# The first norm of an eight-core attention and convolution kernel: another order of its steps on all engines

## What was changed

The diff acts on all engines in the first 30 us, and changes the two norms' epsilon.

- Loads: x comes as one transfer for each tile, but for the first tile, which stays in two halves. The weights' third and fourth tile come in one transfer.
- Epsilon is a fifth column of the statistics, set once by GpSimd. The matmul that added it is gone, in both norms.
- TensorE: 9 warm-up matmuls instead of 12 at the start, and 2, 6, 2, 2, 1, 1, 1 instead of 2, 3, 2, 2, 2, 2, 1 beside the norm. The first mean waits for six of the constants, not for all. Products, means and variances stand in another order. In the last tile the keys and values go ahead of the queries. The next queries' tiles are spread otherwise between the scores for the maxima.
- ScalarE: the order of high parts and weights is another, and both copies of the first queries are made here. The copy on VectorE (line 1272) is gone.
- VectorE: the low part of the first tile and the statistics, means and variances stand in another order. It makes the low part of the last tile's second half, which GpSimd made before.

The diff, cut to its core:

```diff
-    WARM_FIRST, WARM_BESIDE_NORM = 12, (2, 3, 2, 2, 2, 2, 1)
+    WARM_FIRST, WARM_BESIDE_NORM = 9, (2, 6, 2, 2, 1, 1, 1)
...
-        eps_part = sb("eps_part", [P, 2 * PARTS])
...
+                self.stats = sb(name + "_stats", [P, CT, PARTS + 1, 3])
...
-        head = [("tile", 1, c) for c in range(2)] + [("max", 0, n) for n in range(3)]
-        head += [("tile", 1, c) for c in range(2, CT)]
-        head += [("max", 0, n) for n in range(3, 6)] + [("tile", 2, 0), ("max", 0, 6), ("max", 0, 7), ("tile", 2, 1)]
+        head = [("tile", 1, 0)] + [("max", 0, n) for n in range(3)]
+        head += [("tile", 1, 1), ("max", 0, 3), ("tile", 1, 2), ("max", 0, 4), ("max", 0, 5), ("tile", 1, 3)]
+        head += [("max", 0, 6), ("max", 0, 7), ("tile", 2, 0), ("tile", 2, 1)]
...
+                sp.dma_start(x1[:, c, :].rearrange("p (o n) -> p o n", o=1),
+                             x[0:1, c * P:(c + 1) * P].rearrange("o p h w -> p o (h w)")).then_inc(x_loaded[c], 16)
...
+            def load_weights(h):
+                tiles = slice(h, h + 1 if h < CT - 2 else CT)
+                sp.dma_start(kvq_raw[:, tiles, :], kvq_w[:, tiles, :]).then_inc(kvq_loaded[h], 16)
...
-            load_x(0)
+            load_first_x(0)
+            load_first_x(1)
             load_x(1)
             load_weights(0)
             load_x(2)
             load_weights(1)
             load_x(3)
             load_weights(2)
-            load_weights(3)
             sp.dma_start(wq_raw, query_w).then_inc(wq_loaded, 16)
...
-            pool.memset(eps_part[:], EPS * N / PARTS).then_inc(consts_ready, 1)
+            for norm in (n1, n2):
+                pool.memset(norm.stats[:, :, PARTS, 2:3], EPS * N).then_inc(consts_ready, 1)
...
-            centre(n1, 3, centred[3])
             inverse_deviation(n1, 3)
             centred_low(n1, 2, centred[2])
-            centred_low(n1, 3, centred[3])
...
-            spread(n1, 0)
-            centred_high(n1, 0)
-            for c in range(1, CT):
+            for c in range(CT - 1):
                 spread(n1, c)
-                if c < CT - 1:
-                    first_weights_high(c - 1)
-                centred_high(n1, c, (0,))
-                if c == CT - 1:
-                    first_weights_high(c - 1)
-                centred_high(n1, c, (1,))
+                centred_high(n1, c)
+                first_weights_high(c)
+            spread(n1, CT - 1)
+            centred_high(n1, CT - 1, (0,))
             first_weights_high(CT - 1)
-
+            centred_high(n1, CT - 1, (1,))
+
+            act.wait_ge(kv_made, 1)
+            hi(ka[0:KD, half(0)], kv_bank[0][0:KD, :], k_hi)
             act.wait_ge(ring_made, made["queries", 0])
-            first_queries_high(0, slice(0, KD))
-            for j in range(HALVES):
-                act.wait_ge(kv_made, j + 1)
-                hi(ka[0:KD, half(j)], kv_bank[j][0:KD, :], k_hi)
-            act.wait_ge(n1.low_pool, CT)
+            for rows in (slice(0, KD), slice(KD, P)):
+                first_queries_high(0, rows)
+            act.wait_ge(kv_made, 2)
+            hi(ka[0:KD, half(1)], kv_bank[1][0:KD, :], k_hi)
+            act.wait_ge(n1.low_pool, CT - 1)
...
+            def variance_within(norm, c, bank):
+
+                pe.wait_ge(norm.stat_done, (c + 1) * HALVES)
+                pe.matmul(bank[:, 0:PARTS + 1], avg_var[:], norm.stats[:, c, :, 2], start=True, stop=False)
...
-                        pe.wait_ge(q0_hi, 2 * s + 1)
-                    if s == 0:
-                        pe.wait_ge(q0_copied, 1)
+                        pe.wait_ge(q0_hi, 2 * s + 2)
...
-                pe.wait_ge(n1.low_pool, c + 1)
+                if c < CT - 1:
+                    pe.wait_ge(n1.low_pool, c + 1)
+                else:
+                    pe.wait_ge(n1.low_dve, CT + 1)
...
+                pe.matmul(kv_bank[0], kvqh[:, c, 0:P], xh[:, c, half(0)], start=False, stop=False)
                 pe.matmul(q0_bank, kvqh[:, c, P:2 * P], xh[:, c, half(0)], start=False, stop=False)
-                pe.matmul(kv_bank[0], kvqh[:, c, 0:P], xh[:, c, half(0)], start=False, stop=False)
...
+                pe.matmul(kv_bank[0], kvql[:, c, 0:P], xh[:, c, half(0)], start=False, stop=True).then_inc(kv_made, 1)
                 pe.matmul(q0_bank, kvql[:, c, P:2 * P], xh[:, c, half(0)], start=False, stop=True).then_inc(ring_made, 1)
-                pe.matmul(kv_bank[0], kvql[:, c, 0:P], xh[:, c, half(0)], start=False, stop=True).then_inc(kv_made, 1)
...
-            pe.wait_ge(consts_ready, 9)
+            pe.wait_ge(consts_ready, 6)
             pe.wait_ge(avg_ready, 2)
             first_mean(0)
-            warm_up(WARM_BESIDE_NORM[0], st_bank[3])
+            warm_beside_norm(0)
             first_variance(0)
-            warm_up(WARM_BESIDE_NORM[1], st_bank[3])
+            warm_beside_norm(1)
             pe.wait_ge(n1.stat_done, 3)
-            warm_up(WARM_BESIDE_NORM[2], st_bank[3])
+            warm_beside_norm(2)
             first_mean(1)
-            warm_up(WARM_BESIDE_NORM[3], st_bank[3])
+            pe.wait_ge(consts_ready, 10)
+            pe.wait_ge(kvq_loaded[0], 16)
+            warm_beside_norm(3)
+            high_products(0)
             first_variance(1)
-            warm_up(WARM_BESIDE_NORM[4], st_bank[3])
-            high_products(0)
             low_pixel_products(0)
             second_half_low_pixels(0)
+            low_weight_products(0)
             pe.wait_ge(n1.stat_done, 5)
-            warm_up(WARM_BESIDE_NORM[5], st_bank[3])
+            warm_beside_norm(4)
             first_mean(2)
-            low_weight_products(0)
+            warm_beside_norm(5)
+            high_products(1)
             first_variance(2)
-            high_products(1)
-            pe.wait_ge(n1.stat_done, 7)
-            warm_up(WARM_BESIDE_NORM[6], st_bank[3])
-            first_mean(3)
             low_pixel_products(1)
             second_half_low_pixels(1)
+            pe.wait_ge(n1.stat_done, 7)
+            warm_beside_norm(6)
+            first_mean(3)
+            low_weight_products(1)
             first_variance(3)
-            low_weight_products(1)
             high_products(2)
...
+            def variance(norm, c, bank):
+                dve.wait_ge(norm.var_made, c + 1)
+                dve.tensor_reduce(norm.vsum[:, c:c + 1], bank[:, 0:PARTS + 1], AX.X, ALU.add).then_inc(norm.vsum_done, 1)
...
-            tile_statistics(0)
-            mean_and_spread(n1, 0, ob[:, 0, :])
+            half_statistics(0, 0)
+            half_statistics(0, 1)
+            first_mean(0)
+            first_variance(0)
+            centred_low(n1, 0)
             half_statistics(1, 0)
-            variance(n1, 0, ob[:, 1, :])
             half_statistics(1, 1)
-            centred_low(n1, 0)
-            mean_and_spread(n1, 1, ob[:, 0, :])
+            first_mean(1)
+            first_weights_low(0)
             half_statistics(2, 0)
-            variance(n1, 1, ob[:, 1, :])
+            first_variance(1)
             half_statistics(2, 1)
-            first_weights_low(0)
-            mean_and_spread(n1, 2, ob[:, 0, :])
-            tile_statistics(3)
-            variance(n1, 2, ob[:, 1, :])
             centred_low(n1, 1)
-            mean_and_spread(n1, 3, ob[:, 0, :])
+            first_mean(2)
+            half_statistics(3, 0)
+            first_variance(2)
+            half_statistics(3, 1)
             first_weights_low(1)
-            variance(n1, 3, ob[:, 1, :])
+            first_mean(3)
             centred_low(n1, 2)
+            first_variance(3)
             first_weights_low(2)
             centred_low(n1, 3)
             first_weights_low(3)
-
-            dve.wait_ge(q0_hi, 1)
-            dve.tensor_copy(qa[KD:P, 0, 0, :], qa[0:KD, 0, 0, :].bitcast(F32)).then_inc(q0_copied, 1)
+            centred_low(n1, 3, 1)
+
             dve.wait_ge(k_hi, 1)
             lo(ka[KD:P, half(0)], kv_bank[0][0:KD, :], ka[0:KD, half(0)], k_lo)
             for n in range(FIRST_MAXIMA):
```

More of the change, by code:

```diff
@@ L148, in build_program @@
         last_bank = [st_bank[2], st_bank[3], ob[:, 0, :], ob[:, 1, :]]
-        x_loaded = [[sem(f"x{c}{j}_loaded") for j in range(HALVES)] for c in range(CT)]
-        kvq_loaded, wq_loaded = [sem(f"kvq{c}_loaded") for c in range(CT)], sem("wq_loaded")
+        first_x_loaded, x_loaded = [sem(f"x0{j}_loaded") for j in range(HALVES)], [sem(f"x{c}_loaded") for c in range(CT)]
+        kvq_loaded, wq_loaded = [sem(f"kvq{h}_loaded") for h in range(CT - 1)], sem("wq_loaded")
         last_loaded, core_loaded = sem("last_loaded"), sem("core_loaded")
@@ L157, in build_program, with __init__ @@
         class Norm:
-            def __init__(self, name, batches):
-                self.batches = [slice(*b) for b in batches]
-                self.stats = sb(name + "_stats", [P, CT, PARTS, 3])
+            def __init__(self, name):
+                self.stats = sb(name + "_stats", [P, CT, PARTS + 1, 3])
```

(96 more changed lines are left out.)

15 lines of the change are left out of this document (7 added, 8 removed).

## The program it belongs to

```python
def _gn(v, G=32, eps=1e-5):              # group norm, 16 channels a group
    g = v.reshape(B_, G, C_ // G, H_, W_)
    m = mean(g, axis=(2, 3, 4)); s = var(g, axis=(2, 3, 4))
    return ((g - m) / sqrt(s + eps)).reshape(v.shape)

# layer 0: attention, 8 heads of 64; keys and values are shared by the heads
q = einsum('bnd,hkd->bnhk', gn(x), query_proj)
k = einsum('bmd,dk->bmk', gn(x), key_proj); v = einsum('bmd,dv->bmv', gn(x), value_proj)
o = softmax(q @ k) @ v
x = x + einsum('bnhv,dhv->bnd', o, out_proj)
# layer 1: convolution, a Tucker form (first factor, 3x3 core, last factor)
x = x + conv3x3(_gn(x), weight) + bias
```

## Baseline

| what | value |
| --- | --- |
| time, median of 2 runs | 290.28 us (289.28 to 291.29) |
| profiled execution, its own time | 291.44 us |
| its span, on core 1, the slowest | 289.5 us (cores: 285.3 to 289.5) |
| PE busy | 279.7 us (97%) |
| PEld busy | 227.8 us (79%) |
| DVE busy | 209.9 us (73%) |
| ACT busy | 171.5 us (59%) |
| POOL busy | 163.6 us (57%) |
| span from 0 to 24.5 us | the first norm with its key, value and first query products |
| span from 24.5 to 38 us | maxima and queries ahead of the attention, and its first steps |

### Its profile

The page is one execution under the profiler, slowest core; times in us unless marked ns, Lnnn a source line. Parts: engine busy times, 40 slices in busy tenths (PEclk is TensorE's granted clock), DMA queues, the critical chain, the costliest instruction groups (busy, mean ns, idle before and its releaser), DMA issues.

```text
span 289.5 us, 3744 instructions; the slowest of 8 cores (285.3 to 289.5 us)
## 1 busy us (share of the span) xinstructions
PE 279.7 (97%) x1241; PEld 227.8 (79%) x1241; DVE 209.9 (73%) x329; ACT 171.5 (59%) x213; POOL 163.6 (57%) x145
## 2 busy tenths in 40 slices
PE   7899989999999999999999999999999999999994
PEld 6687768888788788788888887888888886777893
DVE  2667899998858868876896799678755959684053
ACT  3456577867667657685775777665544896134001
POOL 6658367787965475763767475294343699141001
PEclk9899999999999999999999999999999999999999
DMA  6940220052031205022210500321000000000034
GB/s 145 314 166 2 55 56 2 3 127 55 1 89 41 55 1 129 3 54 64 65 57 2 127 8 15 68 61 21 0 1 18 3 18 0 0 2 0 0 148 145
DMA packets 15811, 15.35 MB, mean 53 GB/s; under 512 B 8112, under 2 KB 9648, under 8 KB 15792
## 3 DMA queue, kind: packets, MB, share of 16 engines
q1 hardware_dynamic: 15520, 14.85, 20.8%
q10 hardware_dynamic: 272, 0.26, 0.3%
HBM read 7.41 MB, written 2.13 MB: 33 GB/s over the span
## 4 chain that ended last, share of the span: by engine, by line
PE 83%; DVE 9%; DMA 4%; issue 1%; ACT 1%; SPq 0%; DVEq 0%
PE ring L822 10%; PE st L840 9%; PE st L833 9%; PE ob L859 9%; PE ob L855 9%; PE ob L856 9%; PE ring L284 4%; PE ring L285 4%; PE ring L286 4%; DVE pl L1150 2%; DMA x<-x 2%; DVE nmax L1222 2%; PE st L1135 1%; DMA qb<-nmax 1%; PE st L1142 1%; PE st L1136 1%
## 5 line engine op out<-in xcount | busy, mean ns | idle before, releaser
L547 POOL TENSOR_TENSOR pl<-pf,ph 128x512 fp32r<-128x512 f32 x64 | 86.4, 1353 | 67.8 <-ACT ph L692 66.8
L1222 DVE TENSOR_REDUCE nmax<-ring 128x1 f32<-128x512 f32 x120 | 80.2, 683 | 18.3 <-PE ring L822 17.1
L692 ACT ACTIVATE ph<-st 128x1024 fp32r<-128x1024 f32 x64 | 65.7, 1026 | 35.3 <-PE ob L859 35.1
L689 ACT ACTIVATE pf<-st 128x1024 f32<-128x1024 f32 x64 | 65.8, 1028 | 19.9 <-PE st L840 12.9
L1150 DVE TENSOR_TENSOR pl<-pf,ph 128x512 fp32r<-128x512 f32 x64 | 68.8, 1078 | 0.6 <-issue 0.5
L840 PE MATMUL st<-qb,kb 65*128 65x512 f32 x128 | 51.0, 398 | 0.2 <-DMA qb<-nmax 0.2
L859 PE MATMUL ob<-pl,v 128*128 128x512 f32 x128 | 50.6, 395 | 0.4 <-DVE pl L1150 0.4
L833 PE MATMUL st<-qa,ka 128*128 128x512 f32 x128 | 51.0, 399 | 0.0
L855 PE MATMUL ob<-ph,v 128*128 128x512 f32 x128 | 50.6, 395 | 0.0
L856 PE MATMUL ob<-ph,v 128*128 128x512 f32 x128 | 50.2, 392 | 0.0
L822 PE MATMUL ring<-ka,qa 128*128 128x512 f32 x120 | 49.0, 411 | 1.1 <-DVE nmax L1222 1.1
(11 more groups left out here) (229 smaller groups left out, 391.3 us busy)
## 6 DMA issues: line engine op xcount, KB each, us to landing
qa<-qs SPq DMA_DIRECT2D x28, 128.0 KB, 2.7
x<-x SPq DMA_DIRECT2D x8, 256.0 KB, 6.6
qb<-qs SPq DMA_DIRECT2D x14, 128.0 KB, 2.5
rbc<-bounce SPq DMA_DIRECT2D x14, 128.0 KB, 3.4
out<-x SPq DMA_DIRECT2D x7, 256.0 KB, 2.3
wo_raw<-out_w SPq DMA_DIRECT2D x4, 256.0 KB, 3.6
wo_raw<-query_w SPq DMA_DIRECT2D x1, 768.0 KB, 10.3
core_raw<-core_w SPq DMA_DIRECT2D x1, 576.0 KB, 11.1
```

The lines of the kernel that those rows point to most:

```text
L547: pool.tensor_tensor(pl[:, g % 2, cols], pf[:, g % 2, cols], ph[:, g % 2, cols].bitcast(F32), ALU.subtract).then_inc(low_pool, 1)
L689: act.activation(pf[:, g % 2, :], scores, ACT.Exp).then_inc(exp_full, 1)
L692: act.activation(ph[:, g % 2, :], scores, ACT.Exp).then_inc(exp_hi, 1)
L1222: dve.tensor_reduce(nmax2[:, t, j:j + 1], ring_bank(item), AX.X, ALU.max, negate=True).then_inc(max_read, 1)
```

## Timing with the edit

The edit saved 0.79% of the run time.

The changed kernel takes 288.28 us (median of 15 executions, 286.67 upwards), the kernel before 290.47 us beside it. The ratio is 0.9921, 95% interval [0.9892, 0.9950]: faster by 0.8%, some 2.3 us. Executions with a disturbed die are left out of all comparisons; the profiled execution of one experiment was such a one, so its times are used and its profile only where the text names it.

The account below looks back on a forecast made before the run. Small tile-to-tile steps were taken to bound the kernel up to 24.5 us, then busy TensorE to 38; 0.7 + 1.0 + 0.6 = 2.3, taken as 2.0, plus clock 1.2: 290.3 - 2.0 - 1.2 gives 287.1 us, range 284.6 to 289.6.

Parts of the forecast that it names:

- The epsilon matmuls are worth 0.2 us each and mostly hidden.: Matmuls that add epsilon: removing them was put at 0.2 us each, mostly hidden, and not counted in the sum.
- Three fewer warm-ups free 0.7 us at the first mean.: First mean's matmul, run at 6.31 us behind warm-ups though its statistics ended at 5.4: about 0.7 us freed.
- The first tile's low part of 1.85 us on VectorE, moved away, returns about 1 us.: Low part ahead of the second mean: moved before the second tile's statistics, into a wait for x, about 1 us.
- The copy on VectorE gone, ScalarE's step taken on: 0.6 us.: Behind the last tile: the 1.23 us copy goes, ScalarE takes on a 0.6 us step; scores begin 0.6 us earlier.
- 24.5 to 38 us can only begin earlier.: Stretch with TensorE busy 13.33 of 13.50 us: little to squeeze, it can only begin earlier.
- The clock, a third of 3.7 us.: Slowest core at granted clock 0.60 from 12.5 to 16.4 us; denser TensorE may spare that: about 1.2 of 3.7 us.
- The other side, 292 us through later x and a low clock on more cores.: Whole tiles of x land later, three times about 0.7 us, and fewer warm-ups lower more cores' clock: 292 us.

## Afterwards

### Why the prediction was right in its number and wrong in its parts

The prediction said 287.1 us, range 284.6 to 289.6, and within 2%. Measured were 288.28 us, or 2.3 us off the kernel before where 3.2 were forecast. The main cause is one that it had written off: the separate epsilon matmul. With the eight of them put back into the changed kernel, its time is again that of the kernel before (ratio 1.003, interval 0.998 to 1.007), and the span of the median core of the eight goes from 284.4 to 286.4 us. The rest of the change, without the column, thus brings nothing. The column alone, added to the kernel before, brings the median core 1.4 us and the slowest core no time that can be told from noise. So the column is worth 1.4 to 2.0 us on a typical core, and the new order adds at most 0.6 us to it, and only where the column is. Read from the steps that it touches, it is 0.88 us in the second norm and 0.56 to 0.90 in the first. The 2.0 may hold some chance: in its profiled execution three of eight cores had a slow stretch at the first mean, against one, and among the cores without one the median spans differ by 1.5.

- **"The epsilon matmuls are worth 0.2 us each and mostly hidden."** This is the step that failed. The size was right (0.22 us of TensorE's queue each), "hidden" was wrong. The small matmul that finishes a tile's variance stands in TensorE's queue behind that slot and a fixed row of products, and its input is ready before its turn comes. So the rest of the tile's chain (deviation, high weights, products) moves by the whole slot, once a tile: 0.90 us in the first norm of the changed kernel, 0.88 in the second. The prediction looked for the change's effect only in the first 38 us, though the diff named both norms.
- **Three fewer warm-ups free 0.7 us at the first mean.** They did at that point: the first mean is read at 6.53 us instead of 7.13 on the median core. By the second mean it was gone (10.33 against 10.01). With x in halves again the second mean stood at 9.90 and the median core spanned 0.46 us less, so x as whole tiles cost 0.4 to 0.5 us, where the prediction had put 0.3 for it. What took the rest of the 0.7 us is not shown. The nine warm-ups may have cost the slowest core besides; see the clock below.
- **The first tile's low part of 1.85 us on VectorE, moved away, returns about 1 us.** Nothing on a typical core. There VectorE's low part took 0.74 us before and takes 0.74 changed; the 1.85 us were of the slowest core. VectorE and GpSimd started their low parts within 0.1 us of each other, and on two of eight cores VectorE was the one that had to wait. On such a core it delays the second mean by about 1.1 us, and on three of the six such cores of the old order a fall of the clock followed. So this term and that of the clock were both read from one core on which both had happened, and then counted on the typical core too. The Trainium skill, "SBUF — State Buffer", section "Who interferes with whom", says that a VectorE instruction with two inputs in SBUF contends with a GpSimd instruction that reads SBUF, and that the order of issue decides who is blocked; by that rule, the traces agree (0.74 and 1.8 us with VectorE ahead, 1.7 to 1.85 and 1.27 otherwise).
- **The copy on VectorE gone, ScalarE's step taken on: 0.6 us.** About right in size: with all steps behind the last tile put back (that copy, queries ahead of keys, the last low part on GpSimd, the old order between the maxima) the first maxima began 0.48 us later and the median core spanned 0.41 us more. The copy was not priced apart from the others. And they pay only beside the column: with the epsilon matmuls back, putting these steps back too cost the median core 0.19 us (286.56 against 286.37). One place in the attention differs by 0.30 us between these two kernels, for a reason that is open, and that is more than the whole 0.19.
- **24.5 to 38 us can only begin earlier.** Right: from the first maxima to the first exponential it is 9.2 us before and 9.5 changed; the 1.04 us won at its start had become 0.81 at its end.
- **The clock, a third of 3.7 us.** The dip went, the size was not there. Of the kernel before, 67 of 384 core spans had a mean granted clock of 0.994 or less; of the changed one 3 of 120. But the slowest core stood 1.9 to 2.3 us above the median core before and still stands 1.8 above it, a gain of 0.1 to 0.6 us and not 1.2. In place of the old dip some cores have another slow stretch: TensorE runs at half rate from the first mean to 10 us or later, on 1 of 8 cores of the changed kernel and 8 of 32 of it and three variants, on none of 24 in the old order. The slowest core is one of these each time. The profile's clock column does not show this stretch; the distance of the matmuls does (0.43 us instead of 0.23). The clock also decides whether a gain is seen. With the column alone and the old order, the median core gained 1.4 us and the time stayed at a ratio of 1.000 (0.997 to 1.003), as a core at a low clock was the slowest in 8 of 9 executions. How the two effects add up in the slowest core is not settled: its mean span fell by 0.9 us there, about what the interval reaches to either side.
- **The other side, 292 us through later x and a low clock on more cores.** Both parts came, in small. x came later by 0.4 us. Recorded falls of the clock became fewer, but the half-rate stretch at the first mean, which fewer warm-ups would explain, is new. Neither outweighed the column.

The Trainium skill, "TensorE: Matmul & The Clock Gate", section "What's actually happening", gives the array two clocks, 1.2 GHz when idle and 2.4 GHz when working; the trace agrees on the two levels (0.50 and 1.00 granted), with TensorE busy for 0.40 of the 0.95 us ahead of the fall. Another core of that execution was busy for 0.33 of 1.00 us at the same place and kept 1.00.

So of the sum 0.7 + 1.0 + 0.6 + 1.2 one term was about right (0.6, measured 0.4 to 0.5), one was given back at once (0.7), one was absent on a typical core (1.0), one was too large (1.2), and one of 1.4 to 2.0 us was left out. That the total came within range is no merit of the sum.

### What to carry to other kernels

A matmul of four columns took 0.22 us, and that is no small thing where the engine's queue is the chain: count the slots between a statistic and its consumer, in every place where the helper is called, and fold constants into data that goes through anyway. Read the price of a step from a typical core as well as from the slowest, whose rows may show a collision that the others don't have; two instructions of VectorE and GpSimd that start within a tenth of a microsecond are a coin toss, different on each core. Where the slowest core sets the time, look at the median core too, or a gain of 1.4 us on it stays unseen. And read TensorE's rate from the distance of its matmuls, not from the granted clock alone: the changed kernel's slowest core ran at half rate for 4 us under a recorded 1.00.

### What the runs showed of the hardware that was not expected

The toss between VectorE and GpSimd falls at less than 0.1 us: six of 24 cores lost it in the old order, and three of these six fell to 1.2 GHz a little later. In one execution of the kernel before, the six cores that won it spanned 285.3 to 286.3 us, the one that lost it and kept its clock 286.7, and the one that lost both 289.5: against the median of the six (285.9) the step of 1.1 us cost some 0.8 us, and the fall that can follow it nearly 3 more.

TensorE's opening warm-ups start 0.43 us apart on every core, and by 7 us 52 of 64 cores have doubled that rate. With nine warm-ups, 25 of 40 cores had not reached the full rate when they ended; 12 of these 25 then stayed at half rate until 10.1 to 12.1 us, and their second mean stood at 11.5 to 13.0 us against 9.7 to 10.7 on the other 28. With twelve warm-ups, in the old order, none of 24 cores did. The recorded clock is 1.00 all along.

x reaches the eight cores at different times in one execution: with the steps behind the last tile put back the third tile's statistics began at 15.1 us on one core, 2.0 us of that an open wait for x, and at 10.8 to 12.6 on the others.

The two intervals of the attention at (11,2) and (11,3) were together 0.30 us shorter in the changed kernel and in five of the six experiments, on the median of the cores. With both the epsilon matmuls and the steps behind the last tile put back they had the old lengths on all eight cores (3.04 and 5.32 us, against 2.44 and 5.61). Either of the two groups put back by itself left them short, so neither is the cause alone. GpSimd's timeline at that place, core 4, before and then changed:

```profile
170.32 1.29 POOL L547 TENSOR_TENSOR pl<-pf,ph 128x512 fp32r<-128x512 f32 x1 [1.24 <-ACT ph L692]
```

```profile
169.62 1.30 POOL L539 TENSOR_TENSOR pl<-pf,ph 128x512 fp32r<-128x512 f32 x1 [0.94 <-ACT ph L683]
```

What releases it, ScalarE's high part, had ended at 169.89 and at 169.49 us, so GpSimd started 0.43 us behind it before and 0.13 changed. VectorE's low part beside it took 1.40 us instead of 1.11, and TensorE waited for a maximum 0.47 us instead of 0.18. No instruction there differs between the two kernels. Why GpSimd started late is open: no run was made for it.
